# Second attention: the parts of neighbouring batches issued in 16 merged slots per step

## The edit

The two parts of a step are merged. Each step has 16 slots, one per head; a slot issues one head's scores and transposed scores, and then a listed piece of the projection, suffix sums, turn back, context or output projection. Further changes with it:

- PSUM: scores rotate through two banks instead of three, the value products have a bank (`p_v`), and all other pieces rotate through two banks (`p_f`) in the order that `Desk` lists; a piece waits until the piece two before it has been taken out.
- The mask on the scores leaves TensorE: VectorE adds it while it takes the minimum of the negated scores (`tensor_tensor_reduce`, with an output in `junk`).
- The Q/K biases and gates move from VectorE to ScalarE; the V bias is folded into the output bias; the GpSimd addition of it goes; V is copied straight into `va`.
- `va` has three buffers, `vg`, `suf` and `oT` two, `pt` six instead of four; the context has its own `cT`; tokens are normalised in place.
- The maxima are split, turned and loaded in two halves of eight heads, after slot 8 of the same step and slot 0 of the next.
- SyncE's order of transfers is new.

```diff
+RING = 6
+VBUF = 3
+SH = HEADS // 2
+
+PIECES = {0: ("Q0",), 2: ("Q1", "M1"), 3: ("Q2", "B3"), 4: ("Q3",), 6: ("V0", "C0"), 7: ("V1", "C1"), 8: ("B0", "E0"),
+          10: ("E1", "O0"), 11: ("O1", "B1"), 12: ("M0", "E2"), 13: ("A0",), 14: ("E3", "A1"), 15: ("B2",)}
+BEHIND = {"A0": -1, "A1": -1, "Q0": 0, "Q1": 0, "Q2": 0, "Q3": 0, "V0": 0, "V1": 0, "E0": 1, "E1": 1, "E2": 1, "E3": 1,
+          "M0": 1, "M1": 2, "B0": 2, "B1": 2, "B2": 2, "B3": 3, "C0": 3, "C1": 3, "O0": 3, "O1": 3}
+
+
+class Desk:
+    def __init__(self):
+        self.at, self.taken, counts = {}, {}, {"act": 0, "dve": 0}
+        self.order = []
+        for k in range(-1, BATCH + 3):
+            for h in range(HEADS):
+                for piece in PIECES.get(h, ()):
+                    b = k - BEHIND[piece]
+                    if 0 <= b < BATCH:
+                        who = "dve" if piece[0] in "BO" else "act"
+                        counts[who] += 1
+                        self.at[piece, b] = len(self.order)
+                        self.taken[piece, b] = counts[who]
+                        self.order.append((who, counts[who]))
+
+    def bank(self, piece, b):
+        return self.at[piece, b] % 2
+
+    def before(self, piece, b):
+        n = self.at[piece, b]
+        return self.order[n - 2] if n >= 2 else None
...
-        p_s = ps("p_s", [P, 3, 512])
+        p_s = ps("p_s", [P, 2, 512])
         p_t = ps("p_t", [P, 3, 512])
-        p_p = ps("p_p", [P, 2, 512])
+        p_v = ps("p_v", [P, 512])
+        p_f = ps("p_f", [P, 2, 512])
 
...
+            def maxima_in(b, g):
+                sp.wait_ge(f_act, desk.taken[f"M{g}", b])
+                for i in range(3):
+                    sp.dma_start(qs[KR + i:KR + i + 1, b % 2, g * SH:(g + 1) * SH, :].rearrange("a h (i n) -> a (h i) n", n=P),
...
+            def stack(b, g):
+                sp.wait_ge(parts_out, 16 * b + 16)
+                wait(sp, t_ps, 2 * (HEADS * (b - 2) + SH * (g + 1)))
+                for q, to, order in ((0, qs, SPLIT_Q), (1, ks, SPLIT_K)):
+                    for r, part in enumerate(order):
+                        sp.dma_start(to[r * HD:(r + 1) * HD, b % 2, g * SH:(g + 1) * SH, :],
+                                     r_view[b % 2, part, q, :, g * SH:(g + 1) * SH, :]).then_inc(stacked[b % 2][g], 16)
+
+            for k in STEPS:
+                if live(k - 1):
+                    stack(k - 1, 1)
+                if live(k + 1) and k >= 0:
+                    tokens_in(k + 1)
+                if live(k - 3):
+                    residual_in(k - 3)
+                if live(k - 2):
+                    maxima_in(k - 2, 1)
+                if live(k):
+                    parts_to(k)
+                if live(k - 3):
+                    tokens_out(k - 3)
+                if live(k - 1):
+                    maxima_in(k - 1, 0)
+                if live(k):
+                    stack(k, 0)
...
+            def maxima(b, g):
+                act.wait_ge(mt_ps, 2 * b + g + 1)
+                wait(act, m_in[1 - g], 48 * (b + g))
+                nc.scalar.copy(mT[0:3 * SH * BT, :], bank(f"M{g}", b)[0:3 * SH * BT, 0:P // 2].bitcast(BF16)).then_inc(f_act, 1)
+
...
+            spot = {3: 0, 2: 512, 0: 896, 1: 1024}
+
+            def reduce_block(b, h, i, src):
+                n = (i + 1) * P
+                return V.tensor_tensor_reduce(junk[:, h % 2, spot[i]:spot[i] + n], src, mask_s[:, SEQ - n:], -1.0, -MASKED, ALU.add, ALU.min, mneg[:, b % 2, h, i:i + 1])
+
+            def maxima(b, h, m):
+                u = 3 * (HEADS * b + h) + m
+                if m == 0:
+                    wait(dve, smax, u - 3)
+                    if h == 0 and b >= 2:
+                        dve.wait_ge(w_ready, b - 1)
+                        dve.wait_ge(m_ok, 2 * (b - 2) + 2)
+                dve.wait_ge(s_ps, u + 1)
+                src = p_s[:, u % 2, :]
+                if m == 0:
+                    reduce_block(b, h, 3, src).then_inc(smax, 1)
+                elif m == 1:
+                    reduce_block(b, h, 2, src[:, 0:3 * P])
+                    reduce_block(b, h, 0, src[:, 3 * P:4 * P]).then_inc(smax, 1)
+                else:
+                    reduce_block(b, h, 1, src[:, 0:2 * P]).then_inc(smax, 1)
+
...
+            def place(piece, b):
+                last = desk.before(piece, b)
+                if last:
+                    pe.wait_ge(evacuated[last[0]], last[1])
+
...
+            def scores(b, h, m):
+                u = 3 * (HEADS * b + h) + m
+                if m == 0 and h % SH == 0:
+                    pe.wait_ge(stacked[b % 2][h // SH], 192 * (b // 2) + 192)
+                wait(pe, smax, u - 1)
+                for i, lo in (((3, 0),), ((2, 0), (0, 384)), ((1, 0),))[m]:
+                    last = mm(p_s[:, u % 2, lo:lo + (i + 1) * P], qs[0:KR, b % 2, h, i * P:(i + 1) * P], ks[0:KR, b % 2, h, 0:(i + 1) * P],
+                              start=True, stop=True, skip_group_check=True)
+                last.then_inc(s_ps, 1)
+
...
-                        hi = lo + (i + 1) * P
-                        mm(p_s[:, m, lo:hi], query(i), keys(i), start=True, stop=False, skip_group_check=True)
-                        last = mm(p_s[:, m, hi - P:hi], ident_b[:, :], mask_s[:, :], start=False, stop=True, skip_group_check=True)
-                    last.then_inc(s_ps, 1)
...
+            for k in STEPS:
+                for h in range(HEADS):
+                    if live(k - 1):
+                        scores(k - 1, h, 0)
+                        scores(k - 1, h, 1)
+                    if live(k - 2):
+                        weights(k - 2, h, 0)
+                        weights(k - 2, h, 1)
+                    if live(k - 1):
+                        scores(k - 1, h, 2)
+                    G = HG * (k - 2) + h // GH - 1
+                    if 0 <= G < HG * BATCH and h % GH == 0:
+                        sums(G, (0,))
+                    if 0 <= G < HG * BATCH and h % GH == 1:
+                        sums(G, (1, 2, 3))
+                    if h == 0 and live(k):
+                        project(k, 0)
+                    if h == 2 and live(k):
+                        project(k, 1)
+                    if h == 2 and live(k - 2):
+                        maxima(k - 2, 1)
+                    if h == 3 and live(k):
+                        project(k, 2)
+                    if h == 3 and live(k - 3):
+                        back(k - 3, 3)
+                    if h == 4 and live(k):
+                        project(k, 3)
+                    if h == 6 and live(k):
+                        values(k, 0)
+                    if h == 6 and live(k - 3):
+                        context(k - 3, 0)
+                    if h == 7 and live(k):
+                        values(k, 1)
+                    if h == 7 and live(k - 3):
+                        context(k - 3, 1)
+                    if h == 8 and live(k - 2):
+                        back(k - 2, 0)
+                    if h == 8 and live(k - 1):
+                        suffix(k - 1, 0)
+                    if h == 10 and live(k - 1):
+                        suffix(k - 1, 1)
+                    if h == 10 and live(k - 3):
+                        out_project(k - 3, 0)
+                    if h == 11 and live(k - 3):
+                        out_project(k - 3, 1)
+                    if h == 11 and live(k - 2):
+                        back(k - 2, 1)
+                    if h == 12 and live(k - 1):
+                        maxima(k - 1, 0)
+                    if h == 12 and live(k - 1):
+                        suffix(k - 1, 2)
+                    if h == 13 and live(k + 1):
+                        turn(k + 1, 0)
+                    if h == 14 and live(k - 1):
+                        suffix(k - 1, 3)
+                    if h == 14 and live(k + 1):
+                        turn(k + 1, 1)
+                    if h == 15 and live(k - 2):
+                        back(k - 2, 2)
```

More of the change, by code:

```diff
@@ L1238, in stage_b @@
         stacked = [[sem(f"stacked{par}_{g}") for g in range(2)] for par in range(2)]
+        m_in = [sem(f"m_in{g}") for g in range(2)]
         block = st.ctx.enter_context(nc.Block())
         flat = lambda a: a.rearrange("p a n -> p (a n)")
[L1241 to L1258, removed]
+        desk = Desk()
+        evacuated = {"act": f_act, "dve": f_dve}
@@ L1260, in _ @@
+        live = lambda b: 0 <= b < BATCH
+        STEPS = range(-1, BATCH + 3)
         @block.sync
@@ L1270, in _ @@
                 sp.dma_start(bias3[i:i + 1, :], bpart[0:1, i, :]).then_inc(bias_in, 16)
[L1272 to L1300, removed]
             sp.wait_ge(free_ok, 1)
@@ L1304, in _, with tokens_in, residual_in @@
                 sp.dma_start(ks[KR:KM, par, :, :].rearrange("p h (i n) -> p (h i) n", n=P), ones_b[0:3, :].unsqueeze(1).to_broadcast([3, HEADS * BT, P])).then_inc(ones_in, 16)
-            steps(step)
+            def tokens_in(b):
+                sp.wait_ge(xt_ps, 2 * b)
```

(201 more changed lines are left out.)

440 lines of the change are left out of this document (171 added, 269 removed).

## The program it belongs to

```python
Q = (x @ wq.T + bq).reshape(b, l, 16, 16).transpose(0, 2, 1, 3)   # K and V alike
scores = jnp.einsum('bhqd,bhkd->bhqk', Q, K) / scale
scores = jnp.where(causal[None, None], -1e9, scores)
xm = x.mean(axis=1)
policy_w = softmax(gelu(xm @ sw1.T + sb1) @ sw2.T + sb2)
hid = gelu(einsum('bd,pcd->bpc', xm, pw1) + pb1)
gates = softmax(einsum('bpc,phc->bph', hid, pw2) + pb2)
head_gates = einsum('bp,bph->bh', policy_w, gates)
scores = scores * head_gates[:, :, None, None]
attn = softmax(scores, axis=-1)
out = einsum('bhqk,bhkd->bhqd', attn, V)
out = out.transpose(0, 2, 1, 3).reshape(b, l, d) @ wo.T + bo
```

## The kernel as it stood

| what | value |
|---|---|
| median of three runs | 3199.12 us |
| the profiled execution's own time | 3198.28 us |
| its span | 3196.4 us |
| TensorE busy, whole span | 2526.8 us (79%) |
| VectorE / ScalarE / GpSimd busy, whole span | 1744.6 / 882.3 / 972.5 us |
| the maxima reductions (L1561), first to last start | 1577.0 to 2517.1 us |
| 1660 to 2440 us of the span (780 us): TensorE, VectorE, ScalarE, GpSimd busy | 726.91, 500.60, 361.62, 251.59 us |
| granted TensorE clock in that stretch | 1.00 |
| DMA share and rate in that stretch | 0.60, 104 GB/s |
| VectorE reduction of 512, 384, 256, 128 columns | 689, 549, 416, 282 ns |
| other VectorE work on 512 columns of PSUM (copy) / on 256 with an addend | 692 / 424 ns |
| exponential of 512 / 768 columns | 597 / 809 ns |
| one split of Q and K on GpSimd, three per batch | 4.07 us |
| three loads of the maxima, median time to landing | 9.6 us |

### Profiler output for the unedited kernel

One profiled execution on the slowest core, in us unless ns is written; L12 is line 12 of the kernel. 1 busy time (PEld: TensorE's weight loads), 2 busy tenths in 40 slices (PEclk: granted clock), 3 DMA queues, 4 the chain that ended last, 5 costly groups with the idle time before them and its releaser, 6 DMA issues. The chain is left out here.

```text
span 3196.4 us, 38289 instructions
## 1 busy us (share of the span) xinstructions
PE 2526.8 (79%) x14108; PEld 1708.2 (53%) x14125; DVE 1744.6 (55%) x3288; ACT 882.3 (28%) x1566; POOL 972.5 (30%) x542
## 2 busy tenths in 40 slices
PE   1856665543558999985699999999998866999998
PEld 1544443332555666662356666666665555566666
DVE  6499999997452222217356665665665435222221
ACT  0232222220351011101034444444443445101110
POOL 0156666664161111110323234233232016111111
PEclk6987788876759999997689999999999965999999
DMA  3000000000662233314755665566566054223331
GB/s 143 1 0 27 27 26 33 33 28 25 242 232 96 92 108 115 118 53 135 121 90 109 99 102 101 110 102 103 107 100 101 28 200 175 94 94 105 110 115 47
DMA packets 221389, 299.48 MB, mean 94 GB/s; under 512 B 20573, under 2 KB 195709, under 8 KB 218186
## 3 DMA queue, kind: packets, MB, share of 16 engines
q1 hardware_dynamic: 202122, 253.54, 32.2%
q0 software_dynamic: 12448, 32.64, 2.8%
q10 hardware_dynamic: 6688, 11.54, 1.0%
HBM read 197.09 MB, written 101.07 MB: 93 GB/s over the span
## 5 line engine op out<-in xcount | busy, mean ns | idle before, releaser
L1561 DVE TENSOR_REDUCE b_mneg<-b_p_s 128x1 f32<-128x512 f32 (+3 forms) x1024 | 416.8, 484 | 36.1 <-PE b_p_s L1735 36.1
L1433 ACT ACTIVATE b_pt<-b_p_t 128x512 f32<-128x512 f32 (+1 forms) x512 | 340.2, 703 | 290.4 <-PE b_p_t L1747 290.2
L1734 PE MATMUL b_p_s<-b_ks,b_qs 96*128 96x512 bf16 (+3 forms) x1024 | 242.5, 312 | 21.5 <-DMA b_ks<-parts 19.9
L1746 PE MATMUL b_p_t<-b_qs,b_ks 99*128 99x512 bf16 (+3 forms) x1024 | 233.3, 302 | 21.7 <-DVE b_xr L1523 13.9
L542 PE MATMUL a_p_c<-a_ident,a_grp 128*128 128x128 f32 x512 | 81.1, 314 | 214.2 <-DVE a_grp L440 214.2
L1079 PE MATMUL n_p_y<-n_w,n_hT 128*128 128x256 f32 x1024 | 225.0, 380 | 1.6 <-issue 1.0
L1079 PE MATMUL m_p_y<-m_w,m_hT 128*128 128x256 f32 x1024 | 225.0, 380 | 1.5 <-issue 0.8
L1070 PE MATMUL n_p_h<-n_xeT,n_w 128*128 128x512 f32 x512 | 224.3, 596 | 0.9 <-DVE n_xeT L964 0.9
L1070 PE MATMUL m_p_h<-m_xeT,m_w 128*128 128x512 f32 x512 | 224.0, 596 | 0.9 <-DVE m_xeT L964 0.9
L1079 PEld LDWEIGHTS n_p_y<-n_w,n_hT 128*128 128x128 f32 x1024 | 193.2, 190 | 30.9 <-issue 5.3
L1079 PEld LDWEIGHTS m_p_y<-m_w,m_hT 128*128 128x128 f32 x1024 | 193.2, 190 | 30.9 <-issue 5.3
(11 more groups left out here) (414 smaller groups left out, 4884.4 us busy)
## 6 DMA issues: line engine op xcount, KB each, us to landing
m_w<-in_L_ffn_w SPq DMA_DIRECT2D x32, 1024.0 KB, 8.6
n_w<-in_L_ffn_w SPq DMA_DIRECT2D x32, 1024.0 KB, 8.4
parts<-b_qp SPq DMA_DIRECT2D x16, 1536.0 KB, 6.1
b_qs<-parts SPq DMA_DIRECT2D x192, 128.0 KB, 4.6
b_ks<-parts SPq DMA_DIRECT2D x192, 128.0 KB, 7.4
rows<-m_ye ACTq DMA_DIRECT2D x16, 520.0 KB, 16.1
m_xe<-rows SPq DMA_DIRECT2D x16, 520.0 KB, 3.5
n_xe<-rows SPq DMA_DIRECT2D x16, 520.0 KB, 3.5
```

The source lines that it names most:

```text
L1433: nc.scalar.activation(pt[:, g, lo:hi], p_t[:, :, :].rearrange("p a n -> p (a n)")[:, lo:hi], ACT.Exp).then_inc(exp_ev, 1)
L1561: red = lambda i, src: V.tensor_reduce(to(i), src, AX.X, ALU.max, negate=True)
L1734: mm(p_s[:, m, lo:hi], query(i), keys(i), start=True, stop=False, skip_group_check=True)
L1746: mm(p_t[:, bank, lo:lo + SEQ - j * P], key(j), queries(j), start=True, stop=False, skip_group_check=True)
```

## Forecast, written ahead of the run

TensorE was taken as the bound: 52.7 us of work, about 7 us waiting for loads and 1 us small waits make 60.7 us per step, 0.6 less. Over 13 steps 8 us, plus the ends: 3199 - 14, about 3185 us, range 3120 to 3245.

## Timing with the edit

New time over old: 1.0453, so slower.

The changed kernel takes 3339.79 us (median of four runs, 3335.19 to 3354.49), against 3198.74 us before: ratio 1.0453 (which takes in two further runs), 95% interval 1.0424 to 1.0482. It is slower by 141 us. The profiled execution has a span of 3352.8 us, against 3196.4 us. It took 3354.49 us, the longest of all runs of this kernel and 15 us above their median, so the times per step that are read from its trace can be up to 1 us above those of the median run.

The account below looks back on a forecast made before the run.

Parts of the forecast that it names:

- gains of 7.6 us per step elsewhere: Merged step: 3.8 us of mask matmuls, 4 us of gaps and 0.8 us ahead of value products, less 1 us small waits.
- TensorE sets the pace: Second attention before the change: TensorE bounds a step of about 61.3 us, 36.2 of heads and 25.1 of projection and finish.
- 4 us of gaps: Projection and finish part of a step: TensorE waits for copies, an estimated 4 us that merging should fill.
- The loads stand behind the maxima: Next batch's stacked Q and K, first half, in SyncE's order: TensorE waits about 7 us in each step.
- The maxima's own three transfers: SyncE's queue ahead of the twelve stacked Q and K loads: they add about 1 us.
- 12.9 us behind the first issue: Last of twelve stacked Q and K loads: 5.6 us of issuing plus 7.3 us to land.
- strongest way to the other side: VectorE's 64 reductions slow while GpSimd works, holding TensorE: 64 us per step, about 3230 us; slower by over 0.2% overall 0.35.
- The mask's matmuls: Scores on TensorE: removing 64 mask matmuls per step at 0.06 us each saves 3.8 us.
- 52.7 us of TensorE work: TensorE's work in a merged step: 61.3 - 3.8 - 4 - 0.8 us.
- 1 us of small waits: Merged step: small waits add 1 us, beside the wait of about 7 us for the loads.
- VectorE stays below TensorE: Merged step: VectorE gives up the Q/K biases, its reductions get little dearer, and it stays near 47 us.
- The ends of the pipeline: Last two steps, without new projections, save some 5 us each, less for the start-up.

## Review

### Why the prediction was wrong

The main cause of the 141 us is that the loads of the next batch's stacked Q and K are issued too late. In the changed kernel SyncE issues the first half behind the first half of the maxima, which comes out in slot 13 of 16, and in the merged step no long stretch of other TensorE work follows the heads to cover them. TensorE waited 9.6 us per step for them. With these loads alone moved up to right behind the write of the parts, the kernel took 3178.05 us instead of 3339.79 us, and a step 60.8 us instead of 72.6 us (61.3 us before the change).

The prediction was 3185 us with a range up to 3245 us, a small gain. It foresaw this wait, with 7 us, and expected gains of 7.6 us per step elsewhere to pay for it. The wait and its clock cost 11.8 us, and the gains elsewhere came to 0.5 us (61.3 to 60.8 us), after 2.5 us that a held cast took back. Point by point:

- **TensorE sets the pace, with 61.3 us per step before: right.** Twelve steps of the kernel before take 736.0 us, 61.3 us each. The estimate of 4 us of gaps in such a step was right too: TensorE was idle for 4.1 us.
- **The loads stand behind the maxima and TensorE waits for them in each step: right in mechanism, mis-sized at 7 us.** The trace shows 10.90 us at one boundary, and 86.5 us over nine steps, 9.6 us each. Two terms were too small. The maxima's own three transfers were put at 1 us; the first load was issued 2.9 us after the first of them. And the last of the twelve loads was put 12.9 us behind the first issue and landed 14.9 us behind it. That sum added 7.3 us for the landing, which is the median of the K loads, to the time of issuing all twelve; but the last load is the slowest of a set. In the changed kernel it landed 9.6 us after its own issue, and in the kernel before the slowest of such a set took 8.5 us. That the second half of the stack follows at once, as it did not before, is not the reason: the first half's K loads land after a median of 8.1 us so, and after 7.9 us in the kernel where the half is issued alone.
- **Left out: the wait costs more than its length.** TensorE's granted clock falls to 0.50 in the idle stretch and stays there for some 6 us of the next step's work. With TensorE kept busy through the wait by useless matmuls the clock was 1.00 behind the wait and the kernel took 3320.85 us, 19 us less, 1.2 us per step (1.6 us by the traces).
- **Left out: a small cast of VectorE held up by GpSimd.** Half of the maxima is now split into its bf16 parts in slot 8, where GpSimd still works on Q and K. The first cast of it, 0.18 us elsewhere, took 2.97 us and ended within 0.04 us of GpSimd's pass. With this split moved to slot 10, on top of the loads moved, the kernel took 3141.68 us against 3178.05 us, 2.5 us per step. The prediction's strongest way to the other side named VectorE and GpSimd, but for the 64 reductions: with the mask as second operand they take 691 ns for 512 columns where they took 689 ns, also while GpSimd works, so that was wrong. The Trainium skill ("GPSIMD Engine Reference", Specifications) says that GpSimd shares its SBUF interfaces with VectorE, with contention for VectorE instructions in a two-port performance mode or with two SBUF inputs. The trace fits that: the reductions read PSUM and one SBUF operand and were not held. The cast has one SBUF input and was held for 2.97 us, which asks for such a mode; no run shows the mode that it ran in.
- **The mask's matmuls are worth 3.8 us per step: wrong.** With the mask put back on TensorE beside the loads moved, a step took 62.05 us against 60.8 us, 1.25 us. Two things make most of the difference. A head with four mask matmuls takes 0.16 us longer on TensorE and not 0.24 us, 2.6 us per step; why is open. And with two score banks TensorE waits for VectorE where it would gain: it was idle for 4.0 us of a step with the mask on VectorE and for 3.2 us with it on TensorE. Some 0.5 us stay open. VectorE itself hardly got slower: a head's four reductions take 1.73 us with the mask and 1.68 us without.
- **52.7 us of TensorE work and 1 us of small waits: too low.** With the loads and the split moved, no large wait is left in the step, and it still needs 58.3 us instead of 53.7 us. Of the 4.6 us, 2.6 us are the mask (3.8 - 1.25). The other 2.0 us are idle time that the merged step was to fill: of 4.1 us per step 2.4 us are still there, nearly all of it waits for ScalarE to take a bank out (0.4 to 0.8 us each). VectorE stays below TensorE, as the prediction said, with 38 to 40 us per step and not 47 us.
- **The ends of the pipeline: too simple.** The prediction gave 10 us of gain for the last steps and almost nothing for the start. In the changed kernel the first division of a context, which comes once per batch, is 49.7 us later than before; the last four batches take 18 us less. The late loads are part of both. With them moved the first division is 31.6 us later, since a batch's finish is spread over the slots of a step, and the last four batches take 192.7 us instead of 236.0 us: there the gain at the end outweighs the loss at the start.

In sum, a step of 60.7 us was forecast and 72.6 us came, 11.9 us more. The largest failed step is the size of the wait for the loads: 7 us for what cost 11.8 us with its clock (9.6 us of waiting, 1.2 to 1.6 us of clock, the rest not told apart), 4.8 us too little. Nearly as large is TensorE's own pace, 53.7 us for 58.3 us, 4.6 us too little, from the mask and the gaps; and the held cast, at nothing in the sum, cost 2.5 us. The change itself pays once the loads and the cast are moved: 3141.68 us, ratio 0.9834 to the kernel before.

### What to carry to other kernels

When two phases of a loop are merged so that they overlap, look for transfers that the phase in between had covered: in an in-order queue of transfers, put each behind the data that it needs, not behind something unrelated that comes later in the step. When the end of a set of loads matters, take the landing time of its last load and not the median. A small cast of VectorE within SBUF that moves into a stretch where GpSimd works may cost what is left of GpSimd's instruction (2.97 us here) and not its own length (0.18 us). Work taken off TensorE is worth its length only if the engine that takes it over still keeps ahead through the shared banks; here a third of it was left.

### What was not expected of the hardware

- A cast of 128x32 float32 to bf16 within SBUF on VectorE took 2.97 us beside a GpSimd tensor_tensor of 128x2048, and 0.17 to 0.18 us without one; a tensor_tensor_reduce on 512 columns with a PSUM and an SBUF operand took 691 ns, the same as a plain reduction of PSUM (689 ns). It brings one more instruction of 83 ns that reads the accumulator, but the next reduction starts with it, so four of them took 1.73 us against 1.68 us.
- TensorE stopped at 2054.0 us. Its granted clock was 1.00 from 2054 to 2057 us and 0.56 from 2057 to 2060 us; TensorE began again at 2064.93 us, and the clock was still 0.50 from 2066 to 2069 us and 0.67 from 2069 to 2072 us. Keeping TensorE busy through all such waits gave back only 19 us of 3340 us.
- Of twelve loads of 128 KB issued one behind the other in 5.3 us, the first landed 3.2 us after its own issue and the last 9.6 us after its own.
